# The four token stages of layer 0 written as one pipeline instead of four

**Profile.** One profiled execution on the slowest core, in us unless ns is written; L12 is line 12 of the kernel. 1 busy time (PEld: TensorE's weight loads), 2 busy tenths in 40 slices (PEclk: granted clock), 3 DMA queues, 4 the chain that ended last, 5 costly groups with the idle time before them and its releaser, 6 DMA issues.

```text
span 1985.5 us, 35564 instructions
## 1 busy us (share of the span) xinstructions
PE 1483.1 (75%) x11274; PEld 1248.2 (63%) x11275; DVE 1046.6 (53%) x3253; ACT 617.9 (31%) x1254; POOL 836.3 (42%) x1060
## 2 busy tenths in 40 slices
PE   4797787999966878578676877699665547799760
PEld 4796686988854558446564557598544326688550
DVE  4666556644434655557645567244346547384332
ACT  2333223444432323223222323144222112244220
POOL 4553585565532200130083003756333442755646
PEclk9897898999986988779787898799767777899885
DMA  3722323556552112220232012255422443346555
GB/s 117 228 86 78 93 80 108 167 167 158 164 143 59 39 54 86 80 59 23 74 115 69 25 36 84 84 162 161 132 64 74 137 128 105 100 146 163 154 166 177
DMA packets 175218, 215.71 MB, mean 109 GB/s; under 512 B 18800, under 2 KB 156144, under 8 KB 175088
## 3 DMA queue, kind: packets, MB, share of 16 engines
q0 software_dynamic: 28416, 77.63, 14.9%
q1 hardware_dynamic: 100976, 92.32, 14.4%
q10 hardware_dynamic: 45696, 44.05, 6.8%
HBM read 119.56 MB, written 94.37 MB: 108 GB/s over the span
## 4 chain that ended last, share of the span: by engine, by line
PE 54%; DVE 16%; issue 11%; POOL 6%; another core or an unknown queue 6%; ACT 5%; DMA 1%; ACTq 0%; DVEq 0%; POOLq 0%; SPq 0%
PE bank L1468 8%; PE bank L1479 7%; PE bank L1618 7%; PE bank L1480 6%; PE bank L1481 6%; PE bank L1539 4%; POOL queries_high L763 2%; DVE bn_stats L1066 2%; DVE score_maxima L1352 2%; PE bank L1870 2%; PE bank L1813 2%; ACT raw_weights L907 1%; PE bank L1697 1%; DVE score_maxima L1409 1%
## 5 line engine op out<-in xcount | busy, mean ns | idle before, releaser
L746 POOL DMA_INDIRECT rows_and_results<-normalised_by_token,rows_of_slots x336 | 319.3, 950 | 223.2 <-PE bank L1468 134.7
L689 POOL DMA_INDIRECT gathered_results<-slot_results,slot x128 | 121.7, 951 | 389.8 <-DVE combined_rows L1302 282.0
L1250 DVE TENSOR_TENSOR rows_transposed_low<-bank,rows_transposed_high 128x512 fp32r<-128x512 f32 x168 | 116.0, 691 | 268.2 <-ACT rows_transposed_high L836 173.5
L1479 PE MATMUL bank<-expert_gate_up_high,rows_transposed_high 128*128 x672 | 211.3, 314 | 32.4 <-DVE rows_transposed_low L1250 17.4
L761 POOL TENSOR_SCALAR keys_high<-iota,place_in_page_of_choice 128x128 fp32r<-128x128 f32 x96 | 58.0, 604 | 339.6 <-DVE place_in_page_of_choice L1189 332.2
L1480 PE MATMUL bank<-expert_gate_up_low,rows_transposed_high 128*128 x672 | 194.7, 290 | 2.6 <-issue 2.6
L1481 PE MATMUL bank<-expert_gate_up_high,rows_transposed_low 128*128 x672 | 193.5, 288 | 0.0
L1618 PE MATMUL bank<-expert_down,hidden_work 128*128 x672 | 185.3, 400 | 2.6 <-issue 2.0
L1479 PEld LDWEIGHTS bank<-expert_gate_up_high,rows_transposed_high 128*128 128x128 f32 x672 | 132.6, 197 | 46.8 <-issue 45.2
L1479 PE MATMUL bank<-rows_transposed_high,shared_gate_up_high 128*128 128x256 f32 x512 | 160.1, 313 | 0.3 <-DVE hidden_work L1025 0.3
L1480 PE MATMUL bank<-rows_transposed_low,shared_gate_up_high 128*128 128x256 f32 x512 | 153.7, 300 | 0.0
(11 more groups left out here) (275 smaller groups left out, 3694.0 us busy)
## 6 DMA issues: line engine op xcount, KB each, us to landing
slot_results<-rows_and_results ACTq DMA_DIRECT2D x168, 256.0 KB
partial_sums<-rows_and_results SPq DMA_DIRECT2D x96, 256.0 KB, 2.1
rows_and_results<-partial_sums SPq DMA_DIRECT2D x72, 256.0 KB, 3.1
normalised_by_token<-normalised_rows SPq DMA_DIRECT2D x64, 256.0 KB, 2.5
rows_and_results<-in_L_attn_hidden_states SPq DMA_DIRECT2D x32, 256.0 KB, 3.2
normalised_rows<-partial_sums SPq DMA_DIRECT2D x24, 256.0 KB
out<-normalised_rows SPq DMA_DIRECT2D x24, 256.0 KB
rows_and_results<-normalised_by_token,rows_of_slots POOLq DMA_INDIRECT x336
```

What stands on the lines that cost most here:

```text
L689: gp.indirect_dma_start(into[:, t, k, :], None, ys[part], bass.IndirectOffsetOnAxis(ap=slot[:, b, k, 2 * i + t:2 * i + t + 1], axis=0))\
L746: gp.indirect_dma_start(rows[:, i % NS, t, :], None, norm_d, bass.IndirectOffsetOnAxis(ap=listed[:, page:page + 1], axis=0))\
L1250: dve.tensor_tensor(flat(xt_l[:, k]), bank[k][:], flat(xt_h[:, k]).bitcast(F32), ALU.subtract)\
L1479: pe.matmul(out_, lh, rh, start=first, stop=False)
```

**Timings so far.**

| what | value |
|---|---|
| timed runs | 1988.15 us median of 3 (1980.69 to 1991.82) |
| profiled execution | 1987.23 us, its span 1985.5 us |
| PE busy | 1483.1 us, 75% of the span |
| DVE busy | 1046.6 us, 53% |
| POOL busy | 836.3 us, 42% |
| ACT busy | 617.9 us, 31% |
| mean granted TensorE clock | 0.848 of full |

**Reference program.**

```python
logits = flat @ router_w.T
topk_scores, topk_idx = jax.lax.top_k(logits + router_bias, TOPK)
topk_scores = jax.nn.softmax(topk_scores, axis=-1)
...
sh_hidden = jax.nn.silu(flat @ sh_gate.T) * (flat @ sh_up.T)
out = out + sh_hidden @ sh_down.T
...
x = x + 0.5 * _L0_ffn_ref(_layernorm(x, axis=-1), ...)
x = x + _L0_attn_ref(_layernorm(x, axis=-1), ...)
x = x + 0.5 * _L0_ffn_ref(_layernorm(x, axis=-1), ...)
```

**Change tried.** A T phase that follows a T phase is `chained`, and one that is followed by a T phase has a `next`. Only stages 0 to 3 are concerned; all T phases of layer 1 keep their code.

- The fence and SP's waits between chained stages are gone.
- The first two pairs of the next stage are prepared within the stage before: statistics and norm steps of pairs 0 and 1 in DVE's turn 6, statistics of pairs 2 and 3 in turn 8 and their norm steps in turn 9; ACT normalises pair 0 in turn 7 and pair 1 in turn 8; PE transposes the next pair 0 in turn 8, ahead of gate/up 7; its high and low halves are made in turns 8 and 9.
- A chained stage has three norm groups (pairs 0 to 1, 2 to 3, 4 to 7) instead of two, the last behind the choice of turn 2.
- Routing pieces 1 to 5 stand in DVE's turns 0, 2, 3, 4 and 5 (in stage 3, which has no next, piece 4 too is in turn 3) instead of 0, 1, 2, 3, 4; the ranks are multiplied in PE's turn 2 into bank 1 instead of turn 1 into bank 5.
- The 32 inversions go by new tables: none in turn 4, 3 by the end of turn 5, 18 by turn 8, and the remaining 14 in turns 1 to 3 of the next stage; its list is made there in turn 3. Stage 3 does all its 32 itself, 12 of them in the last turn.
- SP loads each slot of `ring` one turn earlier.

```diff
--- before.py
+++ after.py
@@ -424,10 +424,12 @@
             ph["ln_groups"] = groups
-            groups += {"T": 2, "A": PB // 2 + 1}.get(kind, 0)
+            groups += {"T": 3 if kind == "T" and len(phases) and phases[-1]["kind"] == "T" else 2, "A": PB // 2 + 1}.get(kind, 0)
             phases.append(ph)
         for ph in phases:
+            ph["chained"] = bool(ph["kind"] == "T" and ph["n"] and phases[ph["n"] - 1]["kind"] == "T")
+            ph["next"] = phases[ph["n"] + 1] if ph["kind"] == "T" and phases[ph["n"] + 1]["kind"] == "T" else None
             ph["hosts"] = None
@@ -447,9 +449,13 @@
         LN_GROUPS = {"T": ((0, 2), (2, PB)), "A": ((0, 1), (1, 2)) + tuple((i, i + 2) for i in range(2, PB, 2))}
+        def groups_of(ph):
+
+            return ((0, 2), (2, 4), (4, PB)) if ph["chained"] else LN_GROUPS[ph["kind"]]
+
         def ln_group(ph, i):
-            return ph["ln_groups"] + next(n for n, (a, b) in enumerate(LN_GROUPS[ph["kind"]]) if a <= i < b)
+            return ph["ln_groups"] + next(n for n, (a, b) in enumerate(groups_of(ph)) if a <= i < b)
         block = ctx.enter_context(nc.Block())
@@ -527,11 +533,10 @@
                     sp.dma_start(acc_v[ph["b"] * PB + i], ring[:, i]).then_inc(token_stored[i].sem, 16)
-                    if after["kind"] == "T" and i >= 2:
-                        load_when_stored(i - 2)
+                    if after["kind"] == "T" and i >= 1:
+                        load_when_stored(i - 1)
                 if after["kind"] == "T":
-                    for i in range(PB - 2, PB):
-                        load_when_stored(i)
+                    load_when_stored(PB - 1)
                 if ph["n"] == 0:
@@ -558,6 +563,9 @@
                     load_tokens(ph, range(NS))
+                if ph["chained"]:
+                    tokens(ph)
+                    continue
                 if ph["n"]:
...
@@ -811,15 +819,20 @@
                     act.wait_ge(sig.sem, 8 * ph["combined"])
-                apply(0)
-                apply(1)
+                if not ph["chained"]:
+                    apply(ph, 0)
+                    apply(ph, 1)
                 for i in range(PB + 1):
-                    if i < PB:
-                        high(i, i % NS)
+                    if i < PB and not (i == 0 and ph["chained"]):
+                        high(ph, i)
+                    if i == PB and ph["next"]:
+                        high(ph["next"], 0)
                     if i:
-                        tanh(i - 1, (i - 1) % NS)
+                        tanh(i - 1)
                     if i + 2 < PB:
-                        apply(i + 2)
+                        apply(ph, i + 2)
+                    if i >= PB - 1 and ph["next"]:
+                        apply(ph["next"], i - PB + 1)
                 act.drain().then_inc(phase_done["act"].sem, 1)
...
@@ -1032,21 +1046,35 @@
                                              ALU.mult, ALU.add).then_inc(t_out.sem, 1)
-                rows_statistics(0)
-                rows_statistics(1)
-                layer_norm(ph, 0)
-                for i in range(2, 5):
-                    rows_statistics(i)
-                hosted = route_slots(ph["hosts"]) if ph["hosts"] else None
+                def weight_differences():
+                    dve.wait_ge(chosen.sem, chosen.done(ph["t"] + PB - 1, 3))
+                    dve.tensor_tensor(wexp[:, 0, :], top[:, :, 1], top[:, :, 0], ALU.subtract).then_inc(route.sem, 1)
+
+                hosted = route_slots(ph["hosts"], bank[1 if ph["chained"] else 5]) if ph["hosts"] else None
+                listed_late = phases[ph["n"] - 1]["hosts"] if ph["chained"] else None
+                if not ph["chained"]:
+                    rows_statistics(ph, 0)
+                    rows_statistics(ph, 1)
+                    layer_norm(ph, 0)
+                    for i in range(2, 5):
+                        rows_statistics(ph, i)
                 for i in range(PB + 2):
-                    if i < PB:
-                        low(i, i % NS)
-                    if i == 0:
-                        for n in range(5, PB):
-                            rows_statistics(n)
-                        layer_norm(ph, 2)
-                    if hosted and i < ROUTE_CHUNKS:
-                        next(hosted)
+                    if i < PB and not (i == 0 and ph["chained"]):
+                        low(ph, i)
+                    if i == PB + 1 and ph["next"]:
+                        low(ph["next"], 0)
+                    if ph["chained"]:
+                        if i == 0:
+                            next(hosted)
+                        if i == 2:
+                            next(hosted)
+                    else:
+                        if i == 0:
+                            for n in range(5, PB):
+                                rows_statistics(ph, n)
+                            layer_norm(ph, 2)
+                        if hosted and i < ROUTE_CHUNKS:
+                            next(hosted)
                     if 1 <= i <= PB:
@@ -1055,10 +1083,33 @@
                         choose(i - 1, (i - 1) % NS)
-                if hosted:
-                    list_slots(ph["hosts"])
-                dve.wait_ge(chosen.sem, chosen.done(ph["t"] + PB - 1, 3))
-                dve.tensor_tensor(wexp[:, 0, :], top[:, :, 1], top[:, :, 0], ALU.subtract).then_inc(route.sem, 1)
+                    if ph["chained"]:
+                        if i in (1, 2):
+                            rows_statistics(ph, 2 + 2 * i)
+                            rows_statistics(ph, 3 + 2 * i)
+                        if i == 2:
+                            layer_norm(ph, 4)
+                        if i == 3:
+                            next(hosted)
+                            if listed_late:
+                                list_slots(listed_late)
+                        if i == (4 if ph["next"] else 3) or i == 5:
+                            next(hosted)
+                    if ph["next"]:
+                        if i == PB - 2:
+                            rows_statistics(ph["next"], 0)
+                            rows_statistics(ph["next"], 1)
+                            layer_norm(ph["next"], 0)
+                        if i == PB:
+                            weight_differences()
+                            rows_statistics(ph["next"], 2)
+                            rows_statistics(ph["next"], 3)
+                        if i == PB + 1:
+                            layer_norm(ph["next"], 2)
+                if not ph["next"]:
+                    if hosted:
+                        list_slots(ph["hosts"])
+                    weight_differences()
                 dve.drain().then_inc(phase_done["dve"].sem, 1)
...
@@ -1500,10 +1552,13 @@
             def tokens(ph):
-                def turn(i, s):
-                    g, k = ph["t"] + i, s % 2
+                def turn(ph, i):
+                    g, k = ph["t"] + i, i % 2
                     pe.wait_ge(ln_rows.sem, ln_rows.done(ph["ln"] + i))
                     pe.wait_ge(tr_low.sem, tr_low.freed(g, 2))
+                    if i == 3 and ph["chained"]:
+                        r = ph["hosts"]
+                        pe.wait_ge(route.sem, r["route"] + ROUTE_PICKED + ROUTE_RESET * r["start"] + 2)
                     turn_pair(lambda t, c: xn[:, i % NS, t, c * P:(c + 1) * P], k, tr_pe.sem)
@@ -1540,18 +1595,27 @@
                     m.then_inc(dn_pe.sem, 1)
+                listed_late = phases[ph["n"] - 1]["hosts"] if ph["chained"] else None
+                inverted_by = INVERTED_BY if not ph["chained"] else INVERTED_CHAINED if ph["next"] else INVERTED_LAST
                 for i in range(PB + 2):
-                    if i < PB:
-                        turn(i, i % NS)
+                    if i < PB and not (i == 0 and ph["chained"]):
+                        turn(ph, i)
+                    if i == PB and ph["next"]:
+                        turn(ph["next"], 0)
+                    if i == 2 and ph["chained"]:
+                        pe.wait_ge(tr_low.sem, tr_low.done(ph["t"] + 1))
+                        ranks(ph["hosts"], bank[1])
                     if 1 <= i <= PB:
                         gate_up(i - 1, (i - 1) % NS)
                     if i >= 2:
                         down_(i - 2, (i - 2) % NS)
+                    if listed_late and i < 4:
+                        invert(listed_late, INVERTED_LATE[i], INVERTED_LATE[i + 1])
                     if ph["hosts"]:
-                        if i == 1:
-                            ranks(ph["hosts"])
+                        if i == 1 and not ph["chained"]:
+                            ranks(ph["hosts"], bank[5])
                         if i >= 4:
-                            invert(ph["hosts"], INVERTED_BY[i - 4], INVERTED_BY[i - 3])
+                            invert(ph["hosts"], inverted_by[i - 4], inverted_by[i - 3])
                 pe.drain().then_inc(phase_done["pe"].sem, 1)
...
@@ -1899,6 +1964,9 @@
```

(11 more changed lines are left out.)

31 lines of the change are left out of this document (16 added, 15 removed).

**Predicted.** Inside a stage PE was taken as the limit, with 51.1 us of waits for first normalised rows. The terms −23.3 + 8 = −15.3 gave 1971.9, with 0.9 and rounding 1972; range 1957 to 1986.

**Effect.** Faster: a run takes 0.93% less time than it did.

The changed kernel took 1971.87 us in the median of 12 runs (1957.93 to 1977.17), the kernel before 1988.32 in 12; the ratio is 0.9907, with a 95% interval of 0.9885 to 0.9929: 0.9% faster, clear of noise. Its profiled execution spans 1970.9 us against 1985.5.

What follows compares the result with a forecast made beforehand.

Steps and rivals of the forecast that it cites:

- X7: Time at which PE starts the router matmuls of a stage's pair 7; put at 75.1 us in stage 0.
- X0 of stage 1: Time at which PE starts the router matmuls of stage 1's pair 0, put at 84.8 us.
- The addition of 1.8 us for the splits: End of stage 0: GpSimd's weight splits hold DVE's norm steps, 1.3 us and then another 0.5.
- Rival 2: DVE's chains beside GpSimd become the limit: 1980 to 1987 us, chance 0.15.
- routing piece 1: DVE's first routing piece, early in a chained stage, between its first two pairs' router matmuls: 1.45 us.
- the eight steps: A chained stage, from each pair's router start on PE to the next, through the next stage's first: sum 59.1 us.
- The 0.4 for norm chains beside builds: Chained stages: 0.4 us added for each of two norm chains that now run beside GpSimd's builds.
- four falls of 2 us: Two falls of PE's clock in each of stages 1 and 2: 8 us, bounds 0 and 18.
- Stage 3's X0: Time at which PE starts the router matmuls of stage 3's pair 0: 204.1 us, 32.3 earlier than before.
- The tail: End of stage 3: GpSimd's 42 us of builds begin 9.0 later in the stage, so the list is 23.3 us earlier.
- The signs: Profile marks for right or wrong, such as no PE wait over 4 us between 28 and 260 us.
- rival 3: PE stays at 1.2 GHz through stages 1 to 3: slower, up to 2032 us, chance 0.06.

Runs made afterwards that it cites:

- after: The changed kernel itself, with all three boundaries between stages 0 to 3 joined: 1971.87 us, ratio 0.9907 to the kernel before.
- fillers: Unused matmuls in PE's queue ahead of its waits, 38 per joined stage, added to the changed kernel: ratio 0.9894 to the kernel before.
- the kernels with one and two boundaries: The changed kernel with only the first, or the first two, stage boundaries joined, the others as before: ratios 0.9997 and 0.9947 to the kernel before.

**Why the prediction was right.**

It said 1972.0 and the median is 1971.87. This is closer than the method deserves: the runs themselves spread over 19 us, and its own terms, 1987.23 − 15.3 + 0.9, make 1972.8 and not 1972. Part of the agreement is luck, as the second and third points below show. The mechanism was right: short waits in place of long ones, and 9 us given back at the tail. Its steps, against after:

- **Stage 0 and the first boundary.** X7 was put at 75.1 and is 74.52; X0 of stage 1 at 84.8 and is 85.09. The addition of 1.8 us for the splits is about what this profile had (2.1); over eight profiles it should have been 4.4. Rival 2's mechanism is real, and it acts until the last split, near 95 us. The prediction had it ahead of stage 1's X0 only and overlooked it behind: routing piece 1, put at 1.45 us, took 3.7 there, from 89.03 to 92.74, and X0 to X1 was 8.69 for 6.3, though only 6.17 in stage 2.
- **The chained stage.** For the eight steps, without clock, I had 6.3, 6.7, 9.05, 5.8, 8.6, 6.4, 7.0 and 9.2. Stage 2 measured 6.17, 6.96, 8.76, 8.99, 8.31, 9.48, 7.16 and 8.97. Six agree within 0.3; the fourth and sixth are 3.2 and 3.1 over, at low clock. In stage 1 they were 8.69, 8.84, 8.09, 5.79, 7.81, 6.33, 6.91 and 8.97: the first is 2.4 over by the splits, the second 2.1 by the clock, and the third and fifth came 1.0 and 0.8 shorter. The third was no more than DVE's chain: shortening that chain by 1.2 shortened it by 1.2. The 0.4 for norm chains beside builds was not needed: over all the profiles two norm steps beside builds were held, by 0.4 us each (0.61 instead of 0.17).
- **The clock.** I counted four falls of 2 us, 8. The profile has four stretches at low clock in stages 1 and 2; the first cost nothing, as DVE's chain was the limit there, and the others 2.1, 3.2 and 3.1: 8.4. That stages 1 and 2 took 126.22 for my 119.3, 6.9 more, is a sum of several errors: 8.4 for the clock and 2.4 for routing piece 1, less 2.7 by which the other turns were shorter and less the 1.2 that I had added. In another profile of the same stages without fillers they took 119.29. So 8 was right for this profile; it is not a constant of the kernel. The sentence of the Trainium skill ("TensorE: Matmul & The Clock Gate", HAM oscillation) that short gaps leave the clock alone would have had 0 here: the rows of after, with no wait over 2.5 us and 23.9 us of low clock, speak against it, and so do the 10.2 us of the best of the profiles without fillers.
- **Stage 3's X0.** 204.1 and 8 for the clock make 212.1; measured 211.31.
- **The tail.** First build at X0+29.4, measured X0+29.64; 42 us of builds, from 240.95 to 283.00 also 42; 9.0 given back, measured 9.24. PE's idle time behind its last pair is ten waits of 0.85 to 0.99, 9.1 us, for my 10. This is the step on which the number hangs, and the kernels with one and two boundaries show it: the first join alone buys nothing.
- **The signs.** I wrote 233 to 275 for the builds of stage 3 and left the clock term out of those two times; with it they are 241 to 283, as measured. The waits at X1, X3 and X5 were to be 1.6 to 3 us. At X1 they are 2.5 in stage 1 but 0.9 and 1.3 in stages 2 and 3; at X3 1.8, 2.2 and 1.0; at X5 1.4 and 1.7, and none in stage 3. So the waits were there, and the later ones shorter than I said. The granted clock of stages 1 and 2 was 0.91, just above the 0.9 that would have spoken for rival 3. DVE's instructions rose by 51 in the page's count (3253 to 3304), three chains of 17, where I had written 54, and its busy time by 8.3 us, 0.16 each.
- **The rest.** Gather to end is 1.2 us longer than before, which the prediction had at 0. Over the other profiles it went from 1677.6 to 1691.9, so this is noise of the long part, and it bounds what a forecast to the microsecond can mean here.

**What to carry to other kernels.**

When stages are joined, look first at the engine that ends a stage, not at the one that idles at its start: work put off to make room for the join comes back at the last stage, and the first join may pay nothing. Then see in each in-order queue where an engine is put in line for work that another has just begun; here moving a few small matmuls by a turn brought 7 to 10 us, where the whole change had brought 18. And compare one term by marks inside the profile, over several profiles, before believing it: one mark spread over 5.8 us with the code unchanged.

**What the runs showed of the hardware.**

- A step of DVE on 4 columns that begins during GpSimd's subtraction or cast of 512 columns mostly ends with it (68 of 93 in all the profiles), up to 1.25 us instead of 0.16; beside GpSimd's builds on 128 columns 2 of 754 were held.
- The same build costs 0.45 us on DVE and 1.31 on GpSimd.
- With waits of 0.5 to 2.5 us on TensorE, stages 1 and 2 had 10.2 to 23.9 us at 1.2 GHz in about 120, both figures in profiles of nearly the same code; with 26 to 38 small matmuls per stage in the waits it was 3.4 each time.
- In turns where PE is the limit, 3.4 us at 1.2 GHz cost 1.1 to 1.6 us and 6.8 us cost 3.1 to 3.2. In X0 to X1 of stage 1, where DVE's chain is the limit, 3.4 us cost nothing that is seen: 8.69 with them, 8.47 and 8.82 in two profiles without.
